# A gated cross-attention block with a mixture of experts: another order of the head on four engines, and no early bf16 products on TensorE

**Profile.** One profiled execution on the slowest core, in us unless ns is written; L12 is line 12 of the kernel. 1 busy time (PEld: TensorE's weight loads), 2 busy tenths in 40 slices (PEclk: granted clock), 3 DMA queues, 4 the chain that ended last, 5 costly groups with the idle time before them and its releaser, 6 DMA issues.

```text
span 66.4 us, 1260 instructions
## 1 busy us (share of the span) xinstructions
PE 57.1 (86%) x361; PEld 48.8 (74%) x361; DVE 42.0 (63%) x174; ACT 24.4 (37%) x75; POOL 18.9 (28%) x41
## 2 busy tenths in 40 slices
PE   1997989969584999999999999999999999997400
PEld 0334578859373989999999999999999997996300
DVE  2047898527979698624547999642667728897700
ACT  0703437776697243432523222422332233222000
POOL 5404519995726599200023150000000000000000
PEclk9999999999999999999999999999999999999985
DMA  0879940000000000000000005699600000002340
GB/s 0 205 235 320 373 181 0 0 0 0 0 0 5 10 0 0 0 0 0 5 0 0 0 0 161 193 303 289 222 24 3 0 0 5 0 0 85 104 143 9
DMA packets 5256, 4.77 MB, mean 72 GB/s; under 512 B 384, under 2 KB 5120, under 8 KB 5248
## 3 DMA queue, kind: packets, MB, share of 16 engines
q1 hardware_dynamic: 4816, 4.33, 20.6%
q10 hardware_dynamic: 432, 0.35, 2.1%
HBM read 4.15 MB, written 0.52 MB: 70 GB/s over the span
## 4 chain that ended last, share of the span: by engine, by line
PE 60%; DVE 9%; POOL 8%; DMA 7%; ACT 6%; issue 3%; SPq 1%; DVEq 0%; POOLq 0%
PE bank L803 17%; PE bank L804 16%; PE bank L817 11%; DMA x_sb<-in_x_dram 7%; PE bank L830 5%; POOL xn L314 4%; POOL rstd L309 3%; PE bank L955 3%; PE bank L945 3%; PE bank L946 3%; ACT probs L392 2%; PE bank L796 2%; DVE stats L486 2%; ACT L443 2%; DVE final L616 1%
## 5 line engine op out<-in xcount | busy, mean ns | idle before, releaser
L412 ACT ACTIVATE silu_t<-bank 128x256 f32<-128x256 f32 x28 | 10.7, 384 | 22.8 <-PE bank L804 19.0
L588 DVE TENSOR_TENSOR hid<-silu_t,bank 128x256 f32<-128x256 f32 x28 | 11.5, 415 | 5.2 <-PE bank L817 3.3
L803 PE MATMUL bank<-x2nT,shared_sb 128*128 128x256 f32 x32 | 10.0, 394 | 0.9 <-ACT x2nT L401 0.9
L817 PEld LDWEIGHTS bank<-shared_sb,hid 128*128 128x128 f32 x64 | 9.7, 191 | 0.8
L817 PE MATMUL bank<-shared_sb,hid 128*128 128x128 f32 x64 | 9.7, 274 | 0.0
L804 PE MATMUL bank<-x2nT,shared_sb 128*128 128x256 f32 x32 | 9.5, 379 | 0.0
L804 PEld LDWEIGHTS bank<-x2nT,shared_sb 128*128 128x128 f32 x32 | 6.1, 190 | 0.8
L803 PEld LDWEIGHTS bank<-x2nT,shared_sb 128*128 128x128 f32 x32 | 4.8, 192 | 1.1 <-issue 1.1
L830 PE MATMUL bank<-tile_w,hid 128*128 128x128 f32 x32 | 4.8, 278 | 0.6 <-DVE hid L588 0.6
L830 PEld LDWEIGHTS bank<-tile_w,hid 128*128 128x128 f32 x32 | 4.5, 191 | 1.0 <-DVE final L616 0.8
L743 PE MATMUL bank<-fill 128*128 128x512 bf16 x8 | 3.6, 631 | 1.5 <-DVE fill L620 1.5
(11 more groups left out here) (112 smaller groups left out, 108.8 us busy)
## 6 DMA issues: line engine op xcount, KB each, us to landing
tile_w<-in_routed_w_dram SPq DMA_DIRECT2D x10, 192.0 KB, 2.8
shared_sb<-in_shared_w_dram SPq DMA_DIRECT2D x1, 768.0 KB, 6.3
out_dram<-final SPq DMA_DIRECT2D x4, 128.0 KB, 2.3
x_sb<-in_x_dram SPq DMA_DIRECT2D x2, 128.0 KB, 3.9
ctx_sb<-in_ctx_dram SPq DMA_DIRECT2D x2, 128.0 KB, 3.9
x_sb<-in_x_dram SPq DMA_DIRECT2D x1, 256.0 KB, 4.6
ctx_sb<-in_ctx_dram SPq DMA_DIRECT2D x1, 256.0 KB, 4.8
params<-in_attn_params_dram ACTq DMA_DIRECT2D x1, 201.0 KB, 3.1
```

What stands on the lines that cost most here:

```text
L412: nc.scalar.activation(silu_t[:, k % 3, :], bank[UP_BANK[k % 3]][:, 0:256], ACT.Silu).then_inc(silu_ready, 1)
L588: nc.vector.tensor_tensor(hid[:, k % 3, :], silu_t[:, k % 3, :], bank[UP_BANK[k % 3]][:, 256:512], ALU.mult)\
L803: nc.tensor.matmul(dst[:, 0:256], w1, x2nT[:, twos(g), :], start=True, stop=True)
L817: last = nc.tensor.matmul(dst[:, c * P:(c + 1) * P], hid[:, k % 3, i * P:(i + 1) * P], w3s[:, j, :], start=(j == 0 and c == 0), stop=(j == ...
```

**Old kernel.**

- median of 3 runs: 68.79 us (68.44 to 68.81)
- the profiled execution, its own time: 68.47 us
- its span, first to last instruction: 66.4 us
- mean granted TensorE clock: 0.983
- busy: TensorE, VectorE, ScalarE, GpSimd: 57.1, 42.0, 24.4, 18.9 us

**Computes.**

```python
x = x + tanh(g_xattn) * xattn(k=ctx, v=ctx, q=layernorm(x))
x = x + tanh(g_ffn) * ffn(layernorm(x))
# xattn: kp = k Wk^T; vp = v Wv^T + bv; qp = q Wq^T + bq
#        softmax(qp kp^T / sqrt(128)) vp Wo^T + bo
# ffn:   (silu(x w1) * (x w2)) w3, shared, plus the same with the weights of
#        the two experts with the highest sigmoid(x router_w) + bias, times their score
```

**Change tried.** The instructions that do the computation are the same in number and form, with these exceptions. TensorE's eight bf16 products and the memset of their operand are gone. Some copies go to another engine: `copy_h` for pairs 0 to 2 from VectorE to ScalarE, `copy_ctx(2)`, `copy_values(3)`, `copy_probs(2)` and `copy_probs(3)` from ScalarE to VectorE. `normalise(1)` and `normalise2(1)` go from VectorE to GpSimd, `normalise(2)`, `add_bias(0)` and `add_bias(3)` from GpSimd to VectorE. The head, and the middle down to the last shared chunk, stand in another order on all four engines, with other PSUM banks, and one pair of instructions at the end on VectorE changes places.

```diff
 # gpsimd
             inverse_deviation(0)
             inverse_deviation(1)
+            normalise(1)
+            inverse_deviation(2)
+            inverse_deviation(3)
+            normalise(3)
+            inverse_deviation2(0)
+            add_bias(2)
             pool.wait_ge(rows_loaded, 16)
...
-            inverse_deviation(2)
-            normalise(2)
-            inverse_deviation(3)
-            normalise(3)
-            add_bias(0)
             add_bias(1)
-            inverse_deviation2(0)
-            add_bias(2)
             inverse_deviation2(1)
-            add_bias(3)
+            normalise2(1)
             inverse_deviation2(2)
 # scalar: the softmaxes and what stands behind them
-            softmax(2, bank[1])
-            softmax(3, bank[3])
-            copy_probs(2, bank[2])
-            copy_values(3, bank[1])
+            copy_probs(1, bank[7])
+            copy_x2(0, bank[0])
+            softmax(2, bank[3])
+            softmax(3, bank[4])
             nc.scalar.preload_act_table(ACT.Silu)
-            copy_x2(0, bank[5])
-            copy_probs(3, bank[3])
             silu(0)
 # vector: the end
             for g in range(G):
+                if g == 1:
+                    share(SECOND + 3)
                 add_second(g)
-                if g + 2 < G:
-                    share(SECOND + 2 + g)
+                if g == 0:
+                    share(SECOND + 2)
 # tensor: the start
-            pe.wait_ge(fill_ready, 1)
-            keep_busy(8, 7)
             pe.wait_ge(ident_ready, 1)
-            turn_ctx(0, bank[0])
+            turn_ctx(0, bank[1])
-            pe.wait_ge(wo_loaded, 16)
-            nc.tensor.transpose(bank[1][:, 0:D], wo_sb, ident[:, :]).then_inc(wo_turned, 1)
             pe.wait_ge(wq_ready, 1)
             pe.wait_ge(params_loaded, 16)
             nc.tensor.matmul(bank[2][:, 0:D], wk_sb, wq_c[:, :], start=True, stop=True).then_inc(kq_done, 1)
-            turn_ctx(1, bank[3])
+            pe.wait_ge(wo_loaded, 16)
+            nc.tensor.transpose(bank[6][:, 0:D], wo_sb, ident[:, :]).then_inc(wo_turned, 1)
+            turn_x(0, bank[3])
             pe.wait_ge(kq_ready, 1)
-            keys(0, bank[5])
-            turn_x(0, bank[4])
-            keys(1, bank[7])
+            keys(0, bank[4])
 # tensor: the shared chunks
-            for k in range(10, SHARED):
+            for k in range(11, SHARED):
                 share_up(k)
-                share_down(k - 2)
+                share_down(k - 3)
+            share_down(SHARED - 3)
```

More of the change, by code:

```diff
@@ L190, in flamingo_block @@
         xnT_ready = sem("xnT_ready")
-        xb_ready = sem("xb_ready")
+        xb_ready = [sem(f"xb_ready{g}") for g in range(G)]
         scores_done = sem("scores_done")
@@ L196, in flamingo_block @@
         probs_turned = sem("probs_turned")
-        probsT_ready = sem("probsT_ready")
+        probsT_ready = [sem(f"probsT_ready{g}") for g in range(G)]
         pv_done = sem("pv_done")
@@ L462, in _ @@
+            silu(8)
+            squash(3, bank[0])
+            for k in range(9, CHUNKS):
                 silu(k)
@@ L650, in _ @@
+            maximum(3, bank[4])
+            residual(1, bank[2])
             moments_x2(1)
+            copy_probs(2, bank[2])
+            copy_probs(3, bank[0])
+            share(0)
+            share(1)
             invert(2)
[L652 to L653 removed]
+            residual(2, bank[5])
             moments_x2(2)
+            share(2)
             invert(3)
+            add_bias(3)
             residual(3, bank[2])
[L657 to L658 removed]
@@ L675, in _ @@
             share(10)
+            share(11)
             pick_places()
-            share(11)
             count_pairs()
             share(12)
+            sum_shared(0)
+            share(13)
+            share(14)
+            share(15)
             gate_dense()
-            for k in range(13, SHARED):
-                share(k)
             share(FIRST)
@@ L850, in _ @@
+            turn_ctx(1, bank[0])
             pe.wait_ge(bv_ready, 1)
-            nc.tensor.matmul(bank[6][:, 0:D], bv_mat[:, :], woT[:, :], start=True, stop=True).then_inc(bias_done, 1)
-            turn_ctx(2, bank[0])
-            score(0, bank[2])
-            turn_x(1, bank[4])
-            pe.wait_ge(vo_w_ready, 1)
-            values(0, bank[3])
-            turn_ctx(3, bank[1])
-            keys(2, bank[5])
-            pe.wait_ge(bias_ready, 1)
-            score(1, bank[6])
-            values(1, bank[0])
@@ L862, in _ @@
-            turn_probs(0, bank[7])
-            pe.wait_ge(vo_ready, 1)
-            turn_x(2, bank[3])
-            keys(3, bank[2])
-            attend(0, bank[4])
-            score(2, bank[1])
-            turn_probs(1, bank[5])
-            turn_x(3, bank[7])
-            pe.wait_ge(vo_ready, 2)
-            values(2, bank[0])
-            attend(1, bank[6])
-            score(3, bank[3])
-            turn_probs(2, bank[2])
-            values(3, bank[1])
-            pe.wait_ge(x2_ready, 2)
@@ L877, in _ @@
-            attend(2, bank[4])
-            turn_x2(0, bank[5])
-            turn_probs(3, bank[3])
+            nc.tensor.matmul(bank[2][:, 0:D], bv_mat[:, :], woT[:, :], start=True, stop=True).then_inc(bias_done, 1)
+            score(0, bank[1])
+            pe.wait_ge(vo_w_ready, 1)
+            values(0, bank[7])
+            values(1, bank[4])
+            turn_ctx(2, bank[0])
+            keys(1, bank[5])
+            turn_probs(0, bank[6])
+            turn_x(1, bank[3])
+            pe.wait_ge(vo_ready[0], 1)
@@ new lines, in _ @@
+            turn_ctx(3, bank[7])
+            pe.wait_ge(bias_ready, 1)
+            attend(0, bank[2])
+            keys(2, bank[6])
+            pe.wait_ge(ctxT_ready[3], 1)
+            turn_x(2, bank[7])
+            keys(3, bank[0])
+            score(1, bank[1])
+            values(2, bank[5])
+            pe.wait_ge(h_ready[2], 1)
+            values(3, bank[6])
+            pe.wait_ge(vo_ready[1], 1)
+            turn_x(3, bank[4])
+            score(2, bank[3])
+            turn_probs(1, bank[7])
@@ L880, in _ @@
+            pe.wait_ge(h_ready[3], 1)
+            turn_x2(0, bank[0])
+            score(3, bank[4])
+            attend(1, bank[2])
             pe.wait_ge(shared_loaded, 16)
             share_up(0)
-            attend(3, bank[2])
-            pe.wait_ge(x2_ready, 4)
-            share_up(1)
-            turn_x2(1, bank[5])
-            route(0, bank[0])
-            share_up(2)
-            pe.wait_ge(x2_ready, 6)
-            share_down(0)
-            pe.wait_ge(x2_ready, 8)
-            route(1, bank[2])
@@ L892, in _ @@
-            share_up(3)
+            pe.wait_ge(probs_ready, 6)
+            route(0, bank[3])
+            pe.wait_ge(vo_ready[3], 1)
+            share_up(1)
+            pe.wait_ge(x2_ready, 4)
+            turn_probs(2, bank[2])
+            turn_probs(3, bank[0])
+            share_up(2)
+            attend(2, bank[5])
+            share_down(0)
+            share_up(3)
+            pe.wait_ge(probsT_ready[3], 1)
+            turn_x2(1, bank[0])
+            attend(3, bank[2])
             share_down(1)
-            turn_x2(2, bank[5])
```

162 lines of the change are left out of this document (86 added, 76 removed).

**Effect.** Faster: a run takes 5.8% less time than it did.

The changed kernel takes 65.63 us (median of 4 executions: 65.97, 65.29, 66.07, 64.46); the kernel before takes 68.80. The ratio is 0.9425 with a 95% interval of 0.9283 to 0.9568, which of 68.8 us is 64.8 (63.9 to 65.8). Clearly faster, as forecast. The gain is about 3.6 us by the medians and 4.0 by the ratio, where I had forecast 2.65.

A forecast was written before the change was run, and what follows sets the result against it. The head was taken as held by a badly timed chain, and TensorE's products as the bound from 21.08 to 60.50 us. 68.47 − 2.2 (head) − 0.45 (end) = 65.8 us, plus 0.32 for the median: 66.1, range 64.9 to 67.7.

The forecast's parts named there:

- The bound and the place of the gain: Head before the first shared product: held by a badly timed chain, not TensorE's work; 2.2 us to gain there.
- The packed stretch: TensorE from `turn_x(0)` at 6.6 us to the first shared product at 18.0: each product has its input, 8.76 us warm.
- The waits: TensorE's head, between 6.6 us and the first shared product: 0.45 us for all waits, between zero and 2.
- The cold term: TensorE's head without bf16 products: half speed from 6.6 until the clock rises at about 11.0 us, costing 2.2 us.
- From the profiled execution to the median: Whole kernel: 0.32 us added to the profiled execution's 65.8, as the old median stood above its profile, giving 66.1.
- the sum: Profiled execution's time: 68.47 less 2.2 us in the head and 0.45 at the end, 65.8 us.
- Behind the first shared product: TensorE stays full from 18.0 to 58.3 us: the 39.42 us of before plus 0.88 of moved work, 40.3.
- The tight places: Where VectorE feeds TensorE after the head: `hid(0)` at 21.3, wanted at 21.5; `hid(8)` with 0.4 us slack; costed at nothing.
- The end: VectorE's last steps: the last `hid` goes ahead of `final` of pair 1, 0.45 us gained.
- VectorE as the bound: Rival: VectorE or ScalarE bounds the head, or later feeding slips; waits of 1 to 1.5 us, 67.3 us; chance 0.16.
- The clock that stays low: Rival, head from 6.6 to 18 us: each microsecond of rise after 11.0 costs half; up to about 72 us; chance 0.09.
- The cheap ramp: Rival: rise near 9 us or cold time hidden under other engines; head up to 1 us earlier, 65.1 us; chance 0.13.

The follow-up runs named there:

- all eight profiles of the table above: Profiles of the new order: four of the changed kernel (64.72 to 65.97 us), four with bf16 products put back, one with VectorE's old end, one with a ninth product (64.08 to 65.37).

**Why the prediction was right, and where it was off.**

*The bound and the place of the gain.* Right. The old chain through the late copy and the table load was what TensorE waited for; putting that copy back alone costs 2.84 us in its profile and 2.7 by the ratios, of a gain of 4.0, and where it was profiled 1.75 more by the clock that fell. The other steps of the new order were not tried one by one.

*The packed stretch.* `turn_x(0)` was forecast at 6.6 and came at 6.42 to 6.62; the 8.76 us of work between it and the first shared product agree with the profiles. The waits were 0.65 instead of 0.45.

*The cold term.* I took one rise, at 11.0 us, from the one rise of before, and 2.2 us for it. (It took 4.4 us from there, where the row gave 4.6; that is 0.1 us of the term.) The four profiles of the changed kernel show the rise at 9.4 to 11.6, so the term is 1.5 to 2.5 us, on average 2.0, against a head that is warm from the start, and it differs from execution to execution. Against the alternative that matters, the same order with its products, the removal costs 0.7 to 1.0 us: warm, the head has more waits (16.17 less the start at 6.56 and 8.76 leaves 0.85), the middle takes 39.57 us instead of 39.36 (a pause of 0.2 us at 51.7, see below), and in one execution of thirteen the products did not help. The Trainium skill, "TensorE: Matmul & The Clock Gate", under "What's actually happening", says that the moment of the transition differs from run to run by half a microsecond to either side; these profiles agree that it differs, but over 2.2 us from the earliest to the latest. Its figure of under 1% for the ramp, an estimate of 0.66 us here, is less than the 1.5 to 2.5 us that the profiles show in the head, and near the 0.7 to 1.0 us of the comparison of times.

*From the profiled execution to the median.* This is the step that failed, together with the one rise in the cold term. For the profiled execution the sum gave 65.8 us, and it took 65.97; that it came so near is luck in part, since the later rise (0.3 us more) and the waits (0.2 more) cancel what I had too much behind the first shared product (0.33). I then added 0.32, as the old median stands above the old profile. But that profile was a good execution of the old kernel, and the new one a late execution of the new: the median of twelve is 0.8 us below it. The offset belongs to the draw, not to the kernel. The sum with what the four profiles show on average, `turn_x(0)` 0.1 earlier, 0.2 less for the cold, 0.2 more for waits, 0.33 less behind the first shared product and no offset, is 65.4 us, and their times average 65.4. The ratio's 64.8 us goes by the executions at 65.29 and 64.46, of which there is no profile; earlier rises would account for it, which is argued and not shown. The low end of the range, 64.9, allowed for an earlier rise and not for the other terms that came out smaller. And that the median of the first four fell into the range is luck: two of them were late ones.

*Behind the first shared product.* It took 39.36 us to the last dense group (18.51 to 57.87). I had 38.81 (21.08 to 59.89) plus 0.88, which is 39.69. Of the other 0.33, 0.2 is a pause that the kernel before has at 55.86, where the weights wait for `hid`:

```profile
55.86 0.52 PEld L955 LDWEIGHTS bank<-tile_w,hid 128*128 128x128 f32 x4 [0.35 <-DVE hid L588]
```

The changed kernel does not have it, and the new order with its bf16 products has it again (at 51.70 in its second profile); why was not tried. The rest are products that no longer start after a wait. The tight places held: `hid(0)` was there at 22.19 and wanted at 22.43, and TensorE was busy without a pause.

*The end.* 0.45 forecast, 0.47 in the trace.

*The rivals.* VectorE as the bound did not come. The clock that stays low did not come as I drew it, but its price of half a microsecond per microsecond holds in five profiles, and the first 5 us of the packed stretch are cold in the worst profile. The cheap ramp is what the profile at 64.72 us shows, and the two executions at 64.31 and 64.46 us, which were not profiled, stand there by their times: a quarter of twelve instead of one in eight.

**What to carry to other kernels.**

When a stretch becomes packed with TensorE's work, everything that lowers its clock there is paid in full: here rises between 5.2 and 8.6 us go with first shared products within 0.36 us of each other in the loose head, and rises between 6.9 and 11.7 with ones that are up to 2.2 us apart in the tight head. In the times the same eight idle products are worth 0.4 to 0.5 us in the loose head and 0.7 to 1.0 in the tight one. An order that removes waits and the removal of warming products are two changes with opposite signs, to be timed apart. And a forecast of a median needs more than one profile of the kernel before, or a range that holds the draw of the execution.

**What the runs showed of the hardware that I had not expected.**

- The clock row reads 1.00 ahead of the first change that the trace has recorded, also where every product takes twice as long: 6.62 to 11.60 us of the changed kernel, below. Durations tell the level there. Behind the first change it can be trusted here: the fall in the kernel with the late copy reads 0.52.
- A pause of 2.68 us in TensorE, after nearly unbroken work from 6.55 to 18.25 in the kernel with the late copy, was followed by about 3.5 us at half speed in the one execution that was profiled.
- GpSimd and VectorE seem to slow each other in places: a pair of `x2n` on VectorE takes 1.00 us at 16.39 while GpSimd adds bias rows (0.67 in a pair of before at 18.00; 0.99 or 1.00 in all eight profiles of the table above), and `xn` of pair 3 on GpSimd takes 1.82 us at 12.47 instead of 1.58. That they overlap in time is what the traces show; that one slows the other is argued. How much of the head's 0.65 us of waits comes from it was not tried.

```profile
6.62:11.60 4.98, 4.98 (x22) 4.69 (x22) 2.92 (x18) 2.81 (x11) 2.95 (x4) 1.00 0.47 178
```

```profile
16.39 1.00 DVE L551 TENSOR_SCALAR x2n<-x,mean_var,rstd 128x128 f32<-128x128 f32 x2
```

```profile
12.47 1.82 POOL L312 TENSOR_SCALAR xn<-x_sb,mean_var,rstd 128x128 f32<-128x128 f32 x2
...
16.32 0.73 POOL L328 TENSOR_TENSOR xb<-x_sb,bias_rows 128x256 f32<-128x256 f32 x1
```
